# A new order at the change of halves of a selective scan, with one table set for Exp and Ln

### Which function is being tuned?

```python
x_in, z = split(einsum(xn, in_proj_w))
u = silu(conv1d(x_in))
dt_r, B, C = split(einsum(u, x_proj_w), [64, 80])
dt = softplus(einsum(dt_r, dt_proj_w) + dt_proj_b)
A = -exp(A_log)                                # 1024 x 16
h = h * exp(dt_t * A) + (dt_t * u_t) * B_t     # for every t, 1024 x 16
y = sum over states of h * C_t, + u * D_param
y = y * silu(z)
x + gate * einsum(y, out_proj_w)
```

### What does the change do?

Exp and Ln of a tile are done one behind the other, after one load of a table set that has both. On every engine the work at the change of halves is put in a new order: projections of dt for the second half start while the last scans of the first run, in other PSUM banks; clips, steps and products alternate with adds and scans. The deferred products keep two to a step, but the last eight come behind the last step of the first half. The parked half of y is loaded back in two streams (even blocks; odd blocks, in two parts), each with its own semaphore.

```diff
+DT_BANK = (0, 2, 6, 4)
...
-ROW = 8
-FLIP_LAG, MOVE_LAG = 6, 6
+PRODUCTS, PER_STEP, MOVE_LAG = 16 * NT, 2, 6
+LATE = PRODUCTS - 8
+
+
+def deferred_at(m):
+
+    return m // PER_STEP if m < LATE else NS * DL + 2
 
 
 def deferred_units():
 
     units = [("flip", 0, 0, 7, -2), ("flip", 0, 1, 6, -2)]
     for j in range(NT):
-        p = j % 2
-        units.append(("z", j, 0, 7 - p, ROW * j + 1))
-        units.append(("z", j, 1, 6 + p, ROW * j + 3))
+        p, m = j % 2, 16 * j
+        units.append(("z", j, 0, 7 - p, deferred_at(m + 3)))
+        units.append(("z", j, 1, 6 + p, deferred_at(m + 7)))
         if j + 1 < NT:
-            units.append(("flip", j + 1, 0, 6 + p, ROW * j + 4))
-            units.append(("flip", j + 1, 1, 6 + p, ROW * j + 6))
-        units.append(("out", j, 0, 7 - p, ROW * j + 7))
+            units.append(("flip", j + 1, 0, 6 + p, deferred_at(m + 9)))
+            units.append(("flip", j + 1, 1, 6 + p, deferred_at(m + 11)))
+        units.append(("out", j, 0, 7 - p, deferred_at(m + 15)))
     return units
...
-        s_dul = sig("d_u_loaded", 16)
+        s_dul = [sig("d_u_even_loaded", 16), sig("d_u_odd_loaded", 32)]
...
                     if r == 1:
+                        sp.wait_ge(*s_gp.at(b, NU - 1))
+                        sp.nop(nofuse=True)
+                        sp.dma_start(acc[:, 0:NT:2, 512:1024], du_keep.rearrange("p (n d) -> p n d", n=NT)[:, 0:NT:2, :]
+                                     ).then_inc(s_dul[0].sem, 16)
+                        load_wq_wk()
+                    if r == 2:
                         sp.wait_ge(*s_gp.at(b, NU))
                         sp.nop(nofuse=True)
+                        sp.dma_start(acc[:, 1:5:2, 512:1024], du_keep.rearrange("p (n d) -> p n d", n=NT)[:, 1:5:2, :]
+                                     ).then_inc(s_dul[1].sem, 16)
+                    if r == 3:
                         sp.wait_ge(*s_ga.at(b, 16 * NT // 2))
                         sp.nop(nofuse=True)
-                        sp.dma_start(acc[:, :, 512:1024], du_keep.rearrange("p (n d) -> p n d", n=NT)
-                                     ).then_inc(s_dul.sem, 16)
-                        load_wq_wk()
+                        sp.dma_start(acc[:, 5:NT:2, 512:1024], du_keep.rearrange("p (n d) -> p n d", n=NT)[:, 5:NT:2, :]
+                                     ).then_inc(s_dul[1].sem, 16)
...
                 load_next(b + 1)
                 add_part(NS - 2, 0)
-                add_part(NS - 1, 1)
-                add_projected(NT // 2 - 1)
                 for r in range(NS, 2 * NS):
                     for dl in range(DL):
                         inject(r, dl)
+                        if r == NS and dl == 1:
+                            add_part(NS - 1, 1)
+                        if r == NS + 1 and dl == 2:
+                            add_projected(NT // 2 - 1)
                         if dl == 1 and r >= NS + 2:
                             if r == NS + 2:
-                                pool.wait_ge(*s_dul.at(b, 16))
+                                pool.wait_ge(*s_dul[1].at(b, 32))
                             add_part(r - 2, r % 2)
...
+                nc.scalar.preload_act_table_set("natural_log_exp_and_others")
...
+                def soft(n):
+
+                    act.wait_ge(*s_dm.at(b, n + 1))
+                    act.nop(nofuse=True)
+                    nc.scalar.activation(dtmp[:, n % DL, :], dtmp[:, n % DL, :], ACT.Exp).then_inc(s_de.sem, 1)
+                    act.wait_ge(*s_de.at(b, n + 1))
+                    act.nop(nofuse=True)
+                    nc.scalar.activation(dtmp[:, n % DL, :], dtmp[:, n % DL, :], ACT.Ln, bias=1.0).then_inc(s_dl.sem, 1)
+
...
+                        if dg and r == 1 and dl == 1:
+                            move_unit(NU - 1)
...
-                    for pair in (0, 2):
-                        for dl in (pair, pair + 1):
-                            act.wait_ge(*s_dm.at(b, dg * DL + dl + 1))
-                            nc.scalar.activation(dtmp[:, dl, :], dtmp[:, dl, :], ACT.Exp).then_inc(s_de.sem, 1)
-                        if pair:
-                            decay(0, (0, 1))
-                        for dl in (pair, pair + 1):
-                            act.wait_ge(*s_de.at(b, dg * DL + dl + 1))
-                            nc.scalar.activation(dtmp[:, dl, :], dtmp[:, dl, :], ACT.Ln, bias=1.0).then_inc(s_dl.sem, 1)
-                    decay(0, (2, 3))
-                    decay(1)
...
+                soft(0)
+                soft(1)
+                decay_tile(0, 0, 0)
+                soft(2)
+                decay_tile(0, 0, 1)
+                soft(3)
+                decay_tile(0, 0, 2)
+                decay_tile(0, 0, 3)
+                for r in range(1, NS):
+                    decay(0, r)
+                scale_by_c(0, NS - 2, NT - 1, 0)
+                for i in moves_at(NS * DL, NS * DL + 8):
+                    move_unit(i)
+                soft(4)
+                scale_by_c(0, NS - 1, 1, 1)
+                soft(5)
+                scale_by_c(0, NS - 1, 3, 1)
+                decay_tile(1, 0, 0)
+                scale_by_c(0, NS - 1, 5, 1)
+                scale_by_c(0, NS - 1, 7, 1)
+                decay_tile(1, 0, 1)
+                soft(6)
+                decay_tile(1, 0, 2)
+                soft(7)
+                decay_tile(1, 0, 3)
...
-                    dt_and_dtu(0)
-                    dt_and_dtu(1)
-                    scan(0, 0, 0)
-                    dt_and_dtu(2)
-                    scan(0, 0, 1)
-                    dt_and_dtu(3)
-                    scan(0, 0, 2)
-                    scan(0, 0, 3)
...
-                    for n in range(0, NT, 2):
-                        add(NS - 1, n)
-                        if dg + 1 < DG and n in (4, 6):
-                            clip((dg + 1) * DL + (n == 6))
...
+                dt_and_dtu(0)
+                clip(2)
+                dt_and_dtu(1)
+                clip(3)
+                scan(0, 0, 0, 0)
+                dt_and_dtu(2)
+                scan(0, 0, 0, 1)
+                dt_and_dtu(3)
+                scan(0, 0, 0, 2)
+                scan(0, 0, 0, 3)
...
+                clip(4)
+                clip(5)
+                add(0, NS - 1, 0)
+                add(0, NS - 1, 2)
+                dt_and_dtu(4)
+                add(0, NS - 1, 4)
+                dt_and_dtu(5)
+                add(0, NS - 1, 6)
+                clip(6)
+                scan(1, 0, 0, 0)
+                dt_and_dtu(6)
+                clip(7)
+                scan(1, 0, 0, 1)
+                dt_and_dtu(7)
+                scan(1, 0, 0, 2)
+                scan(1, 0, 0, 3)
+                dve.wait_ge(*s_dul[0].at(b, 16))
...
+                def deferred_step(e):
+
+                    for m in range(LATE):
+                        if deferred_at(m) == e:
+                            deferred_product(m)
+
+                project_dt(2)
+                project_dt(3)
                 for dg in range(DG):
-                    if dg:
-                        pe.wait_ge(*s_acc.at(b, dg * NS * DL))
-                        pe.wait_ge(*s_ev.at(b, dg * NS * DL))
-                        pe.wait_ge(*s_ge.at(b, NU))
-                    project_dt(dg * DL + 2)
-                    project_dt(dg * DL + 3)
                     pe.wait_ge(*s_dt.at(b, (dg + 1) * DL))
...
+                        if r == NS - 1:
+                            project_dt(DL + 1)
...
+                            if r == NS - 2 and n == NT - 1:
+                                pe.wait_ge(*s_h.at(b, (r + 1) * DL + 3))
+                                project_dt(DL)
                             if dg == 0:
                                 deferred_step(r * DL + step)
                             if dg:
                                 front_step(b + 1, (r - NS) * DL + step)
-                            if r == NS - 1 and step in (1, 2):
-                                project_dt(DL + (step == 2))
+                            if r == NS - 1 and n == 3:
+                                pe.wait_ge(*s_ge.at(b, NU - 1))
+                                project_dt(DL + 2)
+                        if r == NS - 1:
+                            pe.wait_ge(*s_acc.at(b, NS * DL))
+                            pe.wait_ge(*s_ev.at(b, NS * DL))
+                            project_dt(DL + 3)
+                            pe.wait_ge(*s_dt.at(b, DL + 3))
+                            for m in range(LATE, PRODUCTS):
+                                deferred_product(m)
```

More of the change, by code:

```diff
@@ L720, in _ @@
                         for m in range(NT // 2 - 1):
-                            if r * DL + dl == 2 * ROW * m + ROW + 15:
+                            if r * DL + dl == UNITS[AT["out", 2 * m + 1, 0]][4] + 8:
                                 add_projected(m)
@@ L861, in _ @@
                         nc.scalar.activation(z_ring[:, n % 2, :], z_ring[:, n % 2, :], ACT.Silu).then_inc(s_gs.sem, 1)
```

(206 more changed lines are left out.)

51 lines of the change are left out of this document (removed).

### What does the profiler show before the change?

The page is one execution under the profiler, slowest core; times in us unless marked ns, Lnnn a source line. Parts: engine busy times, 40 slices in busy tenths (PEclk is TensorE's granted clock), DMA queues, the critical chain, the costliest instruction groups (busy, mean ns, idle before and its releaser), DMA issues.

```text
span 7158.7 us, 136172 instructions
## 1 busy us (share of the span) xinstructions
PE 6334.7 (88%) x43360; PEld 4004.7 (56%) x43360; DVE 5937.4 (83%) x7137; ACT 4693.5 (66%) x6673; POOL 3146.6 (44%) x1533
## 2 busy tenths in 40 slices
PE   6998799987999879989799888998799987999878
PEld 2664457644575546745467445764457544575544
DVE  0778989799896998969988799878989799896995
ACT  2665678666685667846777467766678566685664
POOL 0105771067601874018730388105771077601873
PEclk9999899998999989999799998999899998999979
DMA  3425783367923777238762487425783367823776
GB/s 142 150 91 160 178 201 118 115 160 167 238 67 135 166 173 204 72 137 189 179 169 87 137 202 186 136 96 154 178 203 115 120 158 168 233 66 136 168 174 174
DMA packets 432957, 1092.13 MB, mean 153 GB/s; under 512 B 50056, under 2 KB 50184, under 8 KB 428000
## 3 DMA queue, kind: packets, MB, share of 16 engines
q1 hardware_dynamic: 256672, 671.49, 28.5%
q0 software_dynamic: 157120, 378.04, 27.3%
q10 hardware_dynamic: 18432, 33.56, 1.3%
HBM read 564.39 MB, written 250.10 MB: 114 GB/s over the span
## 4 chain that ended last, share of the span: by engine, by line
PE 64%; issue 14%; DVE 8%; POOL 5%; ACT 5%; DMA 3%; SPq 1%; DVEq 1%; ACTq 0%; POOLq 0%
PE ps L1238 39%; PE ps L1483 11%; PE ps L1347 7%; POOL area_s L695 4%; PE ps L1288 3%; ACT area_h L830 2%; DVE area_h L1161 2%; DMA z_keep<-z_st 2%; DVE area_s L1053 2%; PE ps L1290 1%; ACT area_s L821 1%; DVE area_dt L1149 1%; PE ps L1432 1%; DMA area_acc<-area_w 1%; ACT k_stack L798 1%
## 5 line engine op out<-in xcount | busy, mean ns | idle before, releaser
L695 POOL TENSOR_TENSOR area_s<-area_u,area_s 128x1024 f32<-128x1024 f32 x1024 | 2536.6, 2546 | 666.3 <-DVE area_u L1152 387.0
L1161 DVE TENSOR_TENSOR_SCAN area_h<-ps,area_s 128x1024 f32<-128x1024 f32 x1024 | 2333.3, 2279 | 28.4 <-POOL area_s L695 15.0
L1483 PEld LDWEIGHTS ps<-ident,area_h 128*128 128x128 f32 x8192 | 1008.7, 151 | 961.0 <-DVE area_acc L1171 484.9
L1483 PE MATMUL ps<-ident,area_h 128*128 128x128 f32 x8192 | 1201.6, 294 | 382.1 <-DVE area_h L1161 205.7
L821 ACT ACTIVATE area_s<-area_s,negmax 128x1024 f32<-128x1024 f32 x1024 | 1177.6, 1150 | 406.6 <-DVE negmax L1053 406.1
L1053 DVE CUSTOM_DVE_ANT_0 area_s<-ps,area_dt 128x1024 f32<-128x1024 f32 x1024 | 1242.5, 1214 | 106.7 <-PE ps L1238 104.8
L888 ACT ACTIVATE ps<-area_dt,negA 128x1024 f32<-128x1024 f32 x1024 | 1145.9, 1120 | 240.3 <-DVE area_h L1161 120.9
L682 POOL TENSOR_TENSOR area_s<-area_s 128x1024 f32<-128x1024 f32 x64 | 176.1, 2752 | 2495.9 <-ACT area_s L861 2495.9
L874 ACT ACTIVATE area_w<-ps,C_nat 128x512 f32<-128x512 f32 x1024 | 703.8, 687 | 824.7 <-PE ps L1483 811.6
L1347 PE MATMUL ps<-ident,area_s 128*128 128x128 f32 x8192 | 1131.7, 277 | 35.9 <-ACT area_s L821 18.7
L1347 PEld LDWEIGHTS ps<-ident,area_s 128*128 128x128 f32 x8192 | 941.0, 142 | 267.6 <-ACT area_h L830 74.1
(11 more groups left out here) (125 smaller groups left out, 5560.2 us busy)
## 6 DMA issues: line engine op xcount, KB each, us to landing
area_acc<-area_w POOLq DMA_DIRECT2D x256, 1024.0 KB, 8.7
area_s<-b_rows SPq DMA_DIRECT2D x256, 512.0 KB, 5.0
q_stack<-qk_keep SPq DMA_DIRECT2D x520, 128.0 KB, 2.7
k_stack<-qk_keep SPq DMA_DIRECT2D x520, 128.0 KB, 3.2
qk_keep<-q_stack SPq DMA_DIRECT2D x144, 256.0 KB, 5.0
qk_keep<-k_stack SPq DMA_DIRECT2D x144, 256.0 KB, 5.3
area_s<-z_keep SPq DMA_DIRECT2D x72, 512.0 KB, 4.5
y_keep<-area_acc POOLq DMA_DIRECT2D x8, 4096.0 KB, 14.6
```

The costliest lines, as they stand in the source:

```text
L695: pool.tensor_tensor(dbu[:, dl % 2, :], U[:, k // (NS * DL) * DL + dl, :], bb[:, q, :], ALU.mult).then_inc(s_dbu.sem, 1)
L1161: v.tensor_tensor_scan(out=hs[:, q, dl, :], data0=banks(2 * (dl % 2)), data1=dbu[:, dl % 2, :], initial=0.0, op0=ALU.mult, op1=ALU.add).th ...
L1483: last = nc.tensor.transpose(ps[:, 4 + n % 2, dl * P:(dl + 1) * P], hs[:, r % 2, dl, n * P:(n + 1) * P], ident[:, :])
```

### What were the times without the change?

| what | before |
|---|---|
| measured time, median (range) | 7165.17 us (7164.62 to 7170.4) |
| the profiled execution's own time, its span | 7160.22 us, 7158.7 us |
| PE busy | 6334.7 us, 88% |
| VectorE (DVE) busy | 5937.4 us, 83% |
| ScalarE (ACT) busy | 4693.5 us, 66% |
| GpSimd (POOL) busy | 3146.6 us, 44% |
| scans, DVE L1161, x1024 | 2333.3 us, 2279 ns each |
| adds, DVE L1171, x1024 | 746.4 us, 729 ns each |
| decays, ACT L888, x1024 | 1145.9 us, 1120 ns each |
| granted TensorE clock, mean | 0.934 |

### What was expected?

VectorE was taken to wait for late-issued work at two handovers in each of eight passes; (10.3 + 3.6) x 8 = 111 us, 105 of it kept, gave 7060 us. Range 7030 to 7105 us, chance of faster 0.93.

### Faster or slower?

The edit saved 1.4% of the run time.

The changed kernel takes 7065.17 us (median of 4 runs, 7063.87 to 7068.77); the kernel before, run beside it, 7164.9 us. The ratio is 0.986, 95% interval 0.9843 to 0.9877: about 100 us less. The profiled executions span 7062.3 us and 7158.7 us, 96.4 us apart.

What follows compares the result with a forecast made beforehand.

Steps and rivals of the forecast that it cites:

- short of ready work at the handover: Change of halves: of 41.4 us VectorE has 27.8 us of work, and some 13.6 us are waiting.
- The forecast for the change of halves: Last scan of the first half to fourth scan of the second: that scan ends at about 848.7, 10.3 us earlier.
- The reason given for the waiting that remains: Change of halves, new order: what remains of the waiting is Exp and Ln of tiles 6 and 7, behind their clips.
- The forecast for the start of the first half: Last D-times-u product to fourth scan's end: 25.3 us holding 21.6 us of work; nearly all the rest, 3.6 us, goes.
- the sum of 13.9 us a pass: Both handovers together: 10.3 + 3.6 us a pass, over eight passes 111 us, of which 105 were kept.
- The step that failed: Change of halves before: part of VectorE's waiting is for Exp and Ln, taking turns with table loads of 1.28 us.
- idle-time work without a price: Change of halves: the last eight deferred products, before among the last four steps, go into PE's idle time.
- The worry: Two-stream reload: might hold GpSimd back a few us, as its last part waits for the late accumulation into the output.
- The way to slower: Table set not kept: some 12 loads more a pass, 123 us over eight passes, about 7177 us; chance of slower 0.04.
- The gain reached the end: Second half, behind the change of halves: serial on VectorE, it carries the gain to the end.

### Why was the prediction right, and where it was not?

The main cause of the gain is the new order of work at the two places where VectorE is handed from one chain of scans to the next; the one table set counts only on top of it. The new order without the set took 7099.1 us where the kernel before took 7164.2 (ratio 0.9911, 0.9894 to 0.9928), the set without the new order 7167.3 (1.0004, 0.9995 to 1.0014), both together 7065.17 (0.986, 0.9843 to 0.9877). The change took 9.44 us out of the change of halves (41.44 to 32.00 us, in each pass within 0.03) and 4.49 us out of the start of the first half (26.02 to 21.53): 8 x 13.93 = 111.4 us, of which about 100 arrive in the time (7164.9 to 7065.17 us, where 7060 was forecast). Most of the 13.93 us a pass are VectorE's waits for TensorE: 12.6 us at the change of halves became 3.6, and 3.25 at the start became none. Another 1.8 us come from two products of VectorE with u, which are held up less than before by a multiply of GpSimd. What the early projections and the alternation of clips, steps and products do each by themselves was not measured.

- That VectorE is short of ready work at the handover, rather than full, was right. In the 41.45 us of the change of halves VectorE was busy 28.34 and waited 12.6 for TensorE (9.3 ahead of adds for transposes, 3.3 ahead of clips for projections); afterwards it is busy 27.61 of 32.00 us.
- The forecast for the change of halves, 10.3 us less with the fourth scan's end at 848.7 us, came out as 9.44 less, 0.9 too few. That the end fell on 848.67 all the same is luck: the last scan before the stretch had moved up by 0.83 us, too. The reason given for the waiting that remains, Exp and Ln of tiles 6 and 7 behind their clips, was wrong. VectorE waits for these two Ln 0.27 us in all (Ln of tile 6 ends at 835.21, the scan ahead of the step at 835.10, and the step starts at 835.24). What remains is 2.8 us ahead of the clips of tiles 4 and 5 for their projections, 0.8 us ahead of an add for its transposes and 0.3 us for GpSimd. VectorE's work there, reckoned at 27.8 us, is 27.61; so what was mis-sized is the waiting left, 4.4 us where 3.4 was reckoned with.
- The forecast for the start of the first half, 3.6 us less, was right for the first pass, which it was read from: 25.28 to 21.53, 3.75 us. Not all of it was waiting: 2.5 us were waits for projections, and 1.2 us a product that took 2.44 us beside GpSimd and takes 1.25 now. The mean over the passes is 4.49, since in five of the eight the old start took 0.9 to 1.5 us more (26.18 to 26.78); in the second pass that was a clip's wait for its projection, 1.44 us instead of 0.33. The new order takes 21.53 in all eight. So the sum of 13.9 us a pass was met (13.93) partly by luck: 0.9 us less at one place and 0.9 more at the other.
- The step that failed is that Exp and Ln, taking turns with table loads, were part of the waiting at the change of halves before. With the one table set alone, in the old order, the kernel was no faster, and the change of halves took 41.43 us. Eight loads of 1.28 us a pass vanished beside VectorE's work. But for 0.3 us for GpSimd, VectorE's waits were for TensorE's transposes and projections alone.
- The set is needed by the order all the same: without it the change of halves took 37.72 us, since with the projections early the path goes through Exp and Ln, and the loads ahead of Ln stand on it: VectorE waits three times for Ln there, 5.5 us in all, against 0.27 with the set. So the 9.44 us are 3.72 by the order, which without the set has 8 loads a pass more than before, and 5.72 by the set on top. The Trainium skill, in "ScalarE: Activation LUTs", section "Table sets: the hidden batching unit", says that one set holds both Exp and Ln; the trace agrees (one load of 1283 ns serves the whole stretch).
- The last eight deferred products, moved behind the last step of the first half, were forecast as idle-time work without a price. Put back into the last four steps of the first half they cost 3.07 us a pass (35.07 instead of 32.00), 7085.2 us in all: they delay the projection of tile 6, whose bank they use.
- The worry that loading the parked half of y back in two streams (the split reload) would hold GpSimd back did not come true where it was looked for: GpSimd's first accumulation of the second half is issued at 864.34 us, right behind its multiply (862.04 + 2.36). Loading back in one stream cost 17.7 us a pass (7207.9 us in all), a wait of 18.57 us for the reload ahead of one scan: the split is what makes the late products pay.
- The way to slower, a set that isn't kept and some 12 loads a pass more than before, did not happen; with the set left out it came to 8 more than before, 16 more than in the changed kernel. Those 16 loads of 1.28 us a pass, 164 us in all, cost 34 us, since most of them are beside the path, and the kernel was still 65 us faster than before.
- The gain reached the end but for about a tenth: the second half took 1.0 us a pass longer in the changed kernel, and as long with the products back and without the table set (190.4 to 190.5 against 189.4). Most of it, 0.76 us, is one wait in the traces: VectorE's third scan of the last state waits for GpSimd 1.76 us in the mean, 1.00 before. GpSimd's multiply for it stands behind an accumulating DMA, whose issue waits for the one before it to land, 14.9 us after its issue, 14.0 before. The kernels with the split reload have 1.76 to 2.15 us there, those without it 0.83 to 1.21; why that DMA lands later with the split is open, and the passes of the changed kernel differ by up to 1.7 us over the second half.

### What carries over to other kernels?

At a handover between two chains, add up the busy time of the engine that must not idle, and take the wait list for that stretch alone: it named TensorE's late transposes and projections, and didn't name the table loads that stood out on ScalarE. A saving off the path (the table set, 0 us alone) can be worth most of the gain (5.72 of 9.44 us) once a reordering has moved the path onto it, so try such things together and each alone. Work that is moved into idle time needs its buffers free then: here the move of eight products paid only with the reload split by what each part waits for (7065.2 us with the split, 7207.9 without). An end time that falls where it was forecast proves little: here the waits that were left had another cause, which only the wait list showed.

### What did the runs show of the hardware?

A VectorE multiply that reads two SBUF tensors was held up by a GpSimd multiply: where GpSimd's had begun first, VectorE's ended about 1.08 us after it, whether it had started 0.98, 1.65 or 2.18 us behind GpSimd's start. No wait is listed for it; the product is recorded as longer. In the kernel before (start, time; GpSimd's multiply, then VectorE's):

```profile
841.44 2.35 POOL L695 TENSOR_TENSOR area_s<-area_u,area_s 128x1024 f32<-128x1024 f32 x1 [5.89 <-DVE area_u L1152]
...
842.42 2.45 DVE L1152 TENSOR_TENSOR area_u<-area_u,area_dt 128x1024 f32<-128x1024 f32 x1
```

GpSimd ends at 843.79, VectorE's 1.23 us product takes 2.45 and ends at 844.87. In the changed kernel GpSimd's multiply

```profile
827.62 2.35 POOL L709 TENSOR_TENSOR area_s<-area_u,area_s 128x1024 f32<-128x1024 f32 x1 [9.24 <-DVE area_u L1179]
```

ends at 829.97, and the product that starts at 829.27 takes 1.79 us, to 831.06. The same holds in the first half of both kernels: 2.44 us with 1.36 us of overlap, 1.25 with 0.17. Scans and steps, which read PSUM and SBUF, kept their 2.28 and 1.28 us beside GpSimd. The Trainium skill, in "SBUF — State Buffer", section "SBUF: two separate sides", calls the read and write ports shared by the two engines an exclusive lock, taken by a VectorE operation with two SBUF inputs against a GpSimd operation that reads SBUF; the trace agrees, with these numbers. In the new order the two products of a pass that meet a GpSimd multiply start later behind it, and take 1.8 us less together.
